# Attention in a fused fp32 transformer kernel: q and k projected once a sequence and masked for each group of heads

**Profiler page.** How to read it: one execution, slowest core, us unless ns; L and a number is a source line. 1 busy time by engine, 2 the same in 40 slices (tenths; PEclk the granted TensorE clock), 3 DMA queues, 4 the chain that set the end, 5 groups by cost and what they waited for, 6 DMA issues and landing times. The chain is left out here.

```text
span 1411.9 us, 35632 instructions
## 1 busy us (share of the span) xinstructions
PE 1304.2 (92%) x10556; PEld 1112.9 (79%) x10556; DVE 956.2 (68%) x4070; ACT 784.9 (56%) x1886; POOL 780.8 (55%) x1027
## 2 busy tenths in 40 slices
PE   7789999999786879999968999999999979999998
PEld 5567777777584668888857999999988867888887
DVE  5557777776595855565637877888878848556564
ACT  2267778777436424444425666676667644444443
POOL 2068777777434265555424566655678562444453
PEclk9989999999877989999989999999999989999999
DMA  5199930000113011222112222112122102222211
GB/s 154 38 273 272 271 102 0 0 0 2 52 59 112 22 61 30 31 30 29 26 21 58 50 53 50 50 46 50 48 60 56 45 24 66 51 28 31 31 29 16
DMA packets 102600, 85.68 MB, mean 61 GB/s; under 512 B 10503, under 2 KB 90089, under 8 KB 102202
## 3 DMA queue, kind: packets, MB, share of 16 engines
q1 hardware_dynamic: 83796, 65.90, 16.9%
q0 software_dynamic: 17280, 16.17, 6.5%
q10 hardware_dynamic: 1382, 1.83, 0.5%
HBM read 21.32 MB, written 45.78 MB: 48 GB/s over the span
## 5 line engine op out<-in xcount | busy, mean ns | idle before, releaser
L1990 POOL TENSOR_TENSOR attn_z<-attn_top,attn_z 128x256 f32<-128x256 f32 x256 | 156.0, 613 | 65.7 <-DVE attn_top L1937 63.8
L1937 DVE CUSTOM_DVE_ANT_0 attn_z<-banks,rel_bias 128x128 f32<-128x128 f32 (+1 forms) x512 | 149.6, 352 | 36.8 <-PE banks L2085 35.6
L2430 POOL TENSOR_TENSOR ret_rotated<-ret_twins 128x512 f32<-128x512 f32 x64 | 82.1, 1282 | 134.6 <-DVE ret_twins L2340 134.4
L2493 ACT ACTIVATE ret_normed<-banks,ret_head_shift,ret_head_rstd 128x128 f32<-128x128 f32 x256 | 96.3, 458 | 47.3 <-DVE ret_head_shift L2364 47.0
L2023 ACT ACTIVATE attn_prob<-banks 128x384 f32<-128x384 f32 x256 | 118.8, 491 | 6.7 <-PE banks L2095 1.9
L1011 DVE SCALAR_TENSOR_TENSOR moe_block_act<-banks,moe_block_weights,moe_block_gated 128x128 f32<-128x128 f32 x276 | 77.7, 344 | 64.2 <-ACT moe_block_gated L1066 39.4
L1556 DVE SCALAR_TENSOR_TENSOR moe_block_act<-banks,moe_block_weights,moe_block_gated 128x128 f32<-128x128 f32 x276 | 77.9, 344 | 63.1 <-ACT moe_block_gated L1650 38.8
L2095 PE MATMUL banks<-ident,attn_z 128*128 128x128 f32 x768 | 108.6, 277 | 1.0 <-ACT attn_prob L2023 0.7
L2095 PEld LDWEIGHTS banks<-ident,attn_z 128*128 128x128 f32 x768 | 84.0, 140 | 14.6 <-issue 14.4
L2525 PE MATMUL banks<-ret_x_hi,ret_hi 128*128 128x256 f32 x256 | 85.1, 333 | 1.9 <-ACT ret_gate L2486 1.0
L1603 POOL DMA_INDIRECT out<-moe_block_y,moe_taken x37 | 58.5, 1580 | 48.5 <-ACT moe_block_y L1660 41.1
(11 more groups left out here) (366 smaller groups left out, 4256.7 us busy)
## 6 DMA issues: line engine op xcount, KB each, us to landing
slots<-moe_pad SPq DMA_DIRECT2D x12, 2560.0 KB, 23.4
ret_twins<-ret_twins SPq DMA_DIRECT2D x256, 64.0 KB, 2.0
moe_stage<-in_moe_w SPq DMA_DIRECT2D x4, 576.0 KB, 5.7
bias_reversed<-scratch SPq DMA_DIRECT2D x1, 2048.0 KB, 9.7
y_rows<-moe_pad SPq DMA_DIRECT2D x1, 2048.0 KB, 8.8
back_of_seq<-y_rows SPq DMA_DIRECT2D x16, 128.0 KB, 2.3
out<-x_res SPq DMA_DIRECT2D x8, 256.0 KB, 2.3
ret_stage<-in_ret_w SPq DMA_DIRECT2D x16, 96.0 KB, 2.1
```

The costliest lines, as they stand in the source:

```text
L1937: last = dve.tensor_tensor_reduce(out=z[:, s, cols], in0=ps_s[:, i, cols], in1=bias, scale=1.0, scalar=-3.0e38, op0=ALU.add, op1=ALU.max, ...
L1990: pool.tensor_tensor(z[:, s, P:WIDTH], top[:, s, 1:2].to_broadcast([P, WIDTH - P]), z[:, s, P:WIDTH], ALU.subtract).then_inc(shifted1, 1)
L2430: pool.tensor_tensor(rotated[:, k % 2], twins[:, k % 2, 0], twins[:, k % 2, 1], ALU.add).then_inc(rotated_ready, 1)
L2493: last = act.activation(normed[:, r, i, :], ps_o[:, r, i * RET_V:(i + 1) * RET_V], ACT.Identity, bias=head_shift[:, r, i:i + 1], scale=hea ...
```

**Old kernel.**

- time, median of 3 (lowest): 1414.88 us (1412.97)
- the profiled execution: time, span: 1413.66 us, 1411.9 us
- TensorE busy, matmul (PE) / weight load (PEld): 1304.2 us (92%) / 1112.9 us (79%)
- VectorE (DVE) busy: 956.2 us (68%)
- ScalarE (ACT) busy: 784.9 us (56%)
- GpSimd (POOL) busy: 780.8 us (55%)
- mean granted TensorE clock: 0.965 of full speed

**Computes.**

```python
x = x + 0.5 * lora_ffn(layernorm(x))
x = x + attention(layernorm(x))
...
def attention(x, W_attn, b_attn, W_proj, b_proj, bias_table):
    B, T, C = x.shape              # 16, 256, 128
    H = bias_table.shape[1]        # 16 heads of D = 8
    D = C // H
    qkv = x @ W_attn + b_attn
    q, k, v = split(qkv, 3, axis=-1)      # each to B, H, T, D
    att = einsum('bhtd,bhsd->bhts', q, k) * (1.0 / sqrt(D))
    att = att + t5_rel_bias(bias_table, T)
    att = softmax(where(causal, att, -inf))
    y = einsum('bhts,bhsd->bhtd', att, v)
    return y.transpose(0, 2, 1, 3).reshape(B, T, C) @ W_proj + b_proj
```

**Modification.** q and k of a sequence are projected once for all 16 heads, each by one plain fp32 matmul with weights [128, 128] whose columns are reordered: row 32 i + 8 g + d of the result holds head 4 g + i. DVE copies q and adds the bias of k. For each group g ACT multiplies q by a per-partition scale that is zero outside of the group's rows, so the 32-row score matmuls against the unmasked k give one head each. The high and low parts of x and of the weights go, with the work that made them. DVE and POOL have a new order in a step, with layernorm and normalise at leads 14 and 13 instead of 11 and 10; TensorE and ACT keep theirs, with the projection of q and k in one step of four. In the opening the flip stands ahead of the router's matmuls.

```diff
--- before.py
+++ after.py
...
@@ -131,15 +131,9 @@
     def copy_flipped(self, act, n):
         if n == 0:
             act.wait_ge(self.attn_loaded, len(ATTENTION_LOADS) * 16)
-            act.mul(self.attn["q_bias"], self.attn["q_bias"], HEAD_D ** -0.5)
-            act.copy(flat(self.attn["qk_hi"]), flat(self.attn["qk_w"])).then_inc(self.qk_hi_done, 1)
+            act.mul(self.attn["q_bias"][:, :], self.attn["q_bias"][:, :], HEAD_D ** -0.5)
         act.wait_ge(self.flipped, n + 1)
         act.copy(flat(self.attn["rel_bias"])[:, n * 512:(n + 1) * 512], self.bank).then_inc(self.flip_copied, 1)
-
-    def split_qk(self, pool):
-        pool.wait_ge(self.qk_hi_done, 1)
-        pool.tensor_tensor(flat(self.attn["qk_lo"]), flat(self.attn["qk_w"]), flat(self.attn["qk_hi"]).bitcast(F32), ALU.subtract)
-
 
 FLIPS = 8
 
@@ -293,7 +287,7 @@
             if opening:
                 opening.set_half(pool)
             every_step(-4, GROUPS, U, [
-                (4, inverse_std)] + beside(pool, 1) + in_step(lambda n: opening.split_qk(pool), 1, 1))
+                (4, inverse_std)] + beside(pool, 1))
 
         @block.tensor
         def _(pe):
@@ -331,7 +325,7 @@
                 opening.spread_distances(pe)
             pe.wait_ge(ones_ready, 2)
             every_step(-4, GROUPS, U, [
-                (3, transpose_x), (1, transpose_om), (3, router_and_mid), (1, project)] + in_step(lambda n: opening.flip(pe, n), 0, FLIPS))
+                (3, transpose_x), (1, transpose_om)] + in_step(lambda n: opening.flip(pe, n), 0, FLIPS) + [(3, router_and_mid), (1, project)])
 
         @block.scalar
         def _(act):
@@ -1805,7 +1799,6 @@
     GU = 2
     U = GU * HEAD_GROUPS
     Z, PR = 8, 8
-    SCALE = HEAD_D ** -0.5
     with ExitStack() as ctx:
         def sb(name, shape, dt=F32):
             return ctx.enter_context(nc.sbuf_tensor(f"{tag}_{name}", shape, dt))
@@ -1821,9 +1814,9 @@
         rstd = sb("rstd", [P, GU, BATCH_TILES])
         xn = sb("xn", [P, BATCH_TILES, C])
         xnT = sb("xnT", [P, GU, T])
-        x_hi, x_lo = sb("x_hi", [P, GU, T], F32R), sb("x_lo", [P, GU, T], F32R)
         v_aug = sb("v_aug", [P, GU, BATCH_TILES, HEADS, 32])
-        qk = sb("qk", [P, 2, 2, T])
+        q_all, k_all = sb("q_all", [P, GU, T]), sb("k_all", [P, GU, T])
+        q_group = sb("q_group", [P, 2, T])
         z = sb("z", [P, Z, WIDTH])
         top = sb("top", [P, Z, BATCH_TILES])
         prob = sb("prob", [P, PR, WIDTH])
@@ -1839,16 +1832,14 @@
 
         stats_done, aggr_done, eps_added, rstd_done, xn_ready = (sem(n) for n in ("stats_done", "aggr_done", "eps_added", "rstd_done", "xn_ready"))
         xn_transposed, xnT_ready, v_projected, v_ready = (sem(n) for n in ("xn_transposed", "xnT_ready", "v_projected", "v_ready"))
-        qk_projected, qk_copied = sem("qk_projected"), sem("qk_copied")
+        qk_projected, qk_copied, group_ready = sem("qk_projected"), sem("qk_copied"), sem("group_ready")
         scores_ready, biased_done, shifted0, shifted1 = (sem(n) for n in ("scores_ready", "biased_done", "shifted0", "shifted1"))
         z_transposed, prob_ready, av_done, avT_ready, inv_done, y_ready = (sem(n) for n in ("z_transposed", "prob_ready", "av_done", "avT_ready", "inv_done", "y_ready"))
         heads_transposed = sem("heads_transposed")
-        x_hi_ready, x_split, x_biased = sem("x_hi_ready"), sem("x_split"), sem("x_biased")
+        x_biased = sem("x_biased")
         y_transposed, yT_ready, out_ready, x_updated = (sem(n) for n in ("y_transposed", "yT_ready", "out_ready", "x_updated"))
 
         block = ctx.enter_context(nc.Block(no_gpsimd_drain=True))
-
-        QUADS = BATCHES * HEAD_GROUPS
 
         def quad(it, k, back=0):
             return it * U + (k + 1 - back)
@@ -1927,6 +1918,13 @@
                                              w["v_bias"][:, :].rearrange("p (h d) -> p h d", d=HEAD_D), ALU.add)
                 last.then_inc(v_ready, 1)
 
+            def copy_qk(it, k):
+                p = k // HEAD_GROUPS % GU
+                dve.wait_ge(qk_projected, seq(it, k))
+                wait_free(dve, scores_ready, (it * GU + k // HEAD_GROUPS - 1) * HEAD_GROUPS)
+                dve.tensor_copy(q_all[:, p, :], ps_job[:, 0, :])
+                dve.tensor_scalar(k_all[:, p, :], ps_job[:, 1, :], w["k_bias"][:, 0:1], None, ALU.add).then_inc(qk_copied, 1)
+
             def bias_and_max(it, k, i):
                 h, s = k % HEAD_GROUPS * 4 + i, slot(k, i)
                 dve.wait_ge(scores_ready, quad(it, k))
@@ -1958,9 +1956,9 @@
                 dve.tensor_tensor(xs, ps_out, xs, ALU.add).then_inc(x_updated, 1)
 
             software_pipeline(dve, BATCHES // GU, U, [
-                (2, divide), (11, per_seq(0, layernorm)), (5, of_head(0, bias_and_max)), (5, of_head(1, bias_and_max)),
-                (1, per_seq(LAST, residual)), (8, per_seq(0, add_v_bias)), (10, per_seq(0, normalise)),
-                (5, of_head(2, bias_and_max)), (5, of_head(3, bias_and_max))])
+                (2, divide), (5, of_head(0, bias_and_max)), (5, of_head(1, bias_and_max)), (5, of_head(2, bias_and_max)), (5, of_head(3, bias_and_max)),
+                (8, per_seq(0, add_v_bias)), (7, per_seq(0, copy_qk)), (1, per_seq(LAST, residual)),
+                (14, per_seq(0, layernorm)), (13, per_seq(0, normalise))])
 
         @block.gpsimd
         def _(pool):
@@ -1972,12 +1970,8 @@
                 pool.wait_ge(eps_added, seq(it, k))
                 pool.tensor_tensor(rstd[:, p, :], var_eps[:, p, :], neg_half[:, 0:BATCH_TILES], ALU.pow).then_inc(rstd_done, 1)
 
-            def split_x(it, k):
-                p = k // HEAD_GROUPS % GU
+            def add_out_bias(it, k):
                 xs = x_seq(it, k)
-                pool.wait_ge(x_hi_ready, seq(it, k))
-                wait_free(pool, qk_projected, (it * GU + k // HEAD_GROUPS - 1) * HEAD_GROUPS)
-                pool.tensor_tensor(x_lo[:, p, :], xnT[:, p, :], x_hi[:, p, :].bitcast(F32), ALU.subtract).then_inc(x_split, 1)
                 pool.wait_ge(xn_ready, seq(it, k))
                 pool.tensor_tensor(xs, xs, w["proj_bias"][:, :].unsqueeze(1).to_broadcast([P, BATCH_TILES, C]), ALU.add).then_inc(x_biased, 1)
 
@@ -1991,25 +1985,24 @@
                                    z[:, s, P:WIDTH], ALU.subtract).then_inc(shifted1, 1)
 
             software_pipeline(pool, BATCHES // GU, U, [
-                (4, of_head(2, shift)), (4, of_head(3, shift)), (8, per_seq(0, split_x)), (5, of_head(0, shift)),
-                (5, of_head(1, shift)), (11, per_seq(0, inverse_std))])
+                (5, of_head(0, shift)), (5, of_head(1, shift)), (5, of_head(2, shift)), (5, of_head(3, shift)),
+                (8, per_seq(0, add_out_bias)), (14, per_seq(0, inverse_std))])
 
         @block.scalar
         def _(act):
             def copy_xT(it, k):
                 p = k // HEAD_GROUPS % GU
                 act.wait_ge(xn_transposed, seq(it, k))
+                wait_free(act, qk_projected, seq(it, k, 2))
                 act.copy(xnT[:, p, :], ps_x).then_inc(xnT_ready, 1)
-                wait_free(act, qk_projected, (it * GU + k // HEAD_GROUPS - 1) * HEAD_GROUPS)
-                act.copy(x_hi[:, p, :], ps_x).then_inc(x_hi_ready, 1)
-
-            def copy_qk(it, k):
-
-                r, hg = k % 2, k % HEAD_GROUPS
-                act.wait_ge(qk_projected, quad(it, k))
+
+            def take_group(it, k):
+
+                hg = k % HEAD_GROUPS
+                act.wait_ge(qk_copied, seq(it, k))
                 wait_free(act, scores_ready, quad(it, k, 2))
-                act.activation(qk[:, r, 0, :], ps_job[:, 0, :], ACT.Identity, bias=w["q_bias"][:, hg:hg + 1], scale=SCALE)
-                act.activation(qk[:, r, 1, :], ps_job[:, 1, :], ACT.Identity, bias=w["k_bias"][:, hg:hg + 1]).then_inc(qk_copied, 1)
+                act.activation(q_group[:, k % 2, :], q_all[:, k // HEAD_GROUPS % GU, :], ACT.Identity,
+                               bias=w["q_bias"][:, hg:hg + 1], scale=w["q_scale"][:, hg:hg + 1]).then_inc(group_ready, 1)
 
             def shift_tile0(it, k, i):
 
@@ -2034,50 +2027,37 @@
 
             software_pipeline(act, BATCHES // GU, U, [
                 (3, of_head(3, exponent)), (4, of_head(2, shift_tile0)), (9, per_seq(0, copy_xT)), (2, per_seq(LAST, copy_yT)),
-                (3, copy_avT), (4, of_head(0, exponent)), (4, of_head(1, exponent)), (7, copy_qk), (4, of_head(2, exponent)),
+                (3, copy_avT), (4, of_head(0, exponent)), (4, of_head(1, exponent)), (6, take_group), (4, of_head(2, exponent)),
                 (5, of_head(0, shift_tile0))])
 
         @block.tensor
         def _(pe):
             def transpose_x(it, k):
                 pe.wait_ge(xn_ready, seq(it, k))
-                wait_free(pe, qk_copied, (it * GU + k // HEAD_GROUPS) * HEAD_GROUPS - 2)
+                wait_free(pe, qk_copied, seq(it, k, 1))
+                wait_free(pe, x_updated, seq(it, k, 3))
                 for j in range(BATCH_TILES):
```

(58 more changed lines are left out.)

**After the run.** Faster: a run takes 1.0% less time than it did.

The changed kernel took 1394.79 us (median; lowest 1390.75) against 1412.17 us (lowest 1408.07) of the kernel before on the same chips: a ratio of 0.990 with a 95% interval of 0.9877 to 0.9923, 1% faster, or about 14 us. The two medians lie 17.4 us apart, which is at the edge of that interval. One of the 13 executions of the kernel before took 7027 us; that one is slow and the ratio, which is of fast executions, leaves it out. The execution whose profile is shown here is one of the longer ones, 1402.33 us, with a span of 1400.6 us.

What follows compares the result with a forecast made beforehand. It took TensorE as never resting in attention, but head 2's and 3's transposes as held by ACT's exponentials. 1414.9 - 6 - 2 - 5 gave about 1402 us, put at 1401 for a shorter attention start-up; range 1383 to 1412.

Steps and rivals of the forecast that it cites:

- The naive sum of 31 us: Attention, TensorE: 4 x 0.71 us of passes removed less 0.9 us added, 1.9 us a sequence, if all arrived.
- 0.4 us a sequence and 6 us in all: Attention: three steps without a projection gain 0.2 us each, the fourth loses 0.2 us; 6 us in 16 sequences.
- The separate 2 us for ACT: Attention: ACT loses two copies a step and gains one, freeing the fourth exponential earlier; 2 us added.
- The opening at 5 us: Opening: moved flip mostly ends TensorE's 0.65 us wait in about eight steps, and weight splitting goes; 5 us.
- DVE's copies fit its idle time: Attention: DVE's two new copies a sequence stand behind the four heads and should fit in its idle time.
- The strongest way to a slower kernel: Attention: DVE's copies and later v bias make TensorE wait about 1 us a sequence beyond the lost gap.
- The 1424 us named for this case: Whole kernel: forecast time if DVE's copies and later v bias delay TensorE and nothing is gained elsewhere.

**Why the prediction was right.**

It forecast 1401 us from 1414.9, a gain of 14 us; measured were 1394.79 us against 1412.17 us, a ratio of 0.990 (0.9877 to 0.9923), again about 14 us. The main cause of the outcome: the change takes 4 x 0.71 - 0.76 = 2.1 us of TensorE's work out of every four attention steps, but the steps fell only from 18.44 to 17.99 us, since the work stood in a place where TensorE otherwise waits for ACT's exponentials. The attention became 7.6 to 7.9 us shorter, and the opening 5.9 to 8.6 us, of which 5.1 to 5.4 us are the flip's new place.

**The naive sum of 31 us would not arrive: right, and shown.** The prediction said that head 2's transposes wait for head 0's exponential. With the old order and two of the six projection passes left, the distance from the transposes of heads 0 and 1 to those of heads 2 and 3 was 1.19 us, the same as in the changed kernel, which has nothing there in three steps of four; before it was 1.35 us on average. It is the sum of 0.58 us from transposes to exponential, 0.49 us of exponential and 0.12 us to the next transposes. With exponentials cut to a third of their columns (0.49 to 0.26 us) it was 0.98 us and the whole kernel took 1384.31 us, in two executions; with GpSimd's subtraction shortened from 0.61 to 0.40 us, though the profile names GpSimd for part of this wait, it stayed at 1.19 us. And with the output projection, the transposes of x and the projection of v moved into the wait, four steps fell to 16.64 us and the kernel to 1375.61 us, ratio 0.978 (0.9736 to 0.9824). The Trainium skill's page Perfetto Trace Analysis, section Optimization Strategy, says that a gap which repeats steadily on the engine that should be saturated can mean too little SBUF or PSUM for the next tile. The traces fit this: the gap is 0.55 us in every step without a projection, and two PSUM banks hold the transposed scores of four heads. No run gave them a third bank.

**0.4 us a sequence and 6 us in all: right in size, partly by luck, as two small errors cancel.** Measured were 0.45 us a sequence, 7 us in 16, and 7.6 to 7.9 us for the whole stage, against 8 us forecast for attention with ACT's share. The three steps without a projection were to gain 0.2 us each and gained 0.16, since the forecast read the old distance from one step with 1.39 us, where the average is 1.35. The step of the projection was to lose 0.2 us and lost 0.02 at most: its two fp32 products hold TensorE for 0.76 us (186.80 to 187.56) and not 0.9, about as long as the six passes, 0.71 us. So 3 x 0.16 - 0.02, about 0.46 us, stands for 3 x 0.2 - 0.2 = 0.4. The separate 2 us for ACT, whose fourth exponential would come earlier, were not shown by themselves, and what more than 7 us the attention gave has no cause shown: taking the masking of q out from between the exponentials left four steps at 17.99 us.

**The opening at 5 us: right direction, a little small.** The forecast let TensorE's 0.65 us wait for the transposed x mostly go in eight steps. In the kernel before with the flip alone moved, the wait fell to 0.24 us, a step of the opening from 5.09 to 4.60 us, and the attention started at 59.1 us, where two traces of the kernel before have 63.8 and 66.8. With the flip put back in the changed kernel a step was 5.09 us again and the start 63.3 us instead of 57.9 to 58.2. By that comparison the flip gives 5.1 to 5.4 us of the term of 5 us, and the whole opening gave 5.9 to 8.6 us. That the splitting of the weights, which went too, gives anything is not shown: 63.3 us with it gone and the flip put back lies within 0.5 us of one of the two starts before.

**DVE's copies fit its idle time: right.** The strongest way to a slower kernel was that they would make TensorE wait about 1 us a sequence. Between 100 and 320 us the list of the changed kernel's waits has 0.3 us in which TensorE waits for DVE. With the old order on DVE and GpSimd four steps took 18.14 us and the kernel 1395.5 us, so even that order cost 0.15 us a sequence. That is still a third of the 0.45 us gained, and the forecast had no term for the order. The 1424 us named for this case do not follow from its words: 1 us in each of 16 sequences on 1414.9 us is 1431 us, and 1425 us if the 6 us of the attention are kept.

**Not foreseen: the second feed-forward.** It took 57.4 and 66.2 us in two executions of the changed kernel, and 56.1 to 67.8 us over all kernels here: 8.8 us between two executions of one kernel, against a gain of 14 us. Only the comparison of many runs shows the 1%; the first pair of traces, 1411.9 and 1400.6 us, would have given 11 us. At an equal mean clock, 0.966 to 0.967, the kernels lie about 15 us apart. The changed kernel had a mean clock of 0.957 or less in 5 of 14 executions and the kernel before in 1 of 49; whether the change causes this is open.

**What to carry to other kernels.**

An engine that is busy all the time can still be in a place where its work hides another engine's latency: before taking work out, look at what the next instruction waits for, here the exponentials that free two PSUM banks, and count only the part beyond that. When the work goes, put other work of the same engine there; the same instructions in another place brought the ratio to the kernel before from 0.990 to 0.978 here. When a wait depends on several semaphores, test the engine that the profile names by shortening its instruction before believing the name.

**What was unexpected of the hardware.**

TensorE's granted clock in the second feed-forward differs between executions of one kernel. In both traces of the changed kernel it fell to 0.5, the lower level of 1.2 GHz, shortly before TensorE stood still for 5.1 us between the stages: in the second trace it was 0.50 over 2 us in which TensorE still worked for 1.06 us. The stage took 66.2 us at a mean of 0.54, in which TensorE was busy for 55.64 us, or 57.4 us at a mean of 0.70 and 43.86 us busy, with the same kernel and the same 256 matmuls. The clock rose to 1.0 at about 423 us in one and at about 385 us in the other (until about 402), and TensorE had been busy nearly without a break since about 378 us in both. In a third trace, with 24 matmuls added at the beginning of the stage, the clock fell under them, was 1.0 for about 7 us and then 0.51 for 40 us in which TensorE was busy for 37.89 us; the stage took 67.8 us and the kernel 1402.91 us. The Trainium skill's page TensorE: Matmul & The Clock Gate, Part 1, has sustained activity bring the full clock back; in this stretch it did not for 40 us, and the measurement decides. The same page also warns that the recorded clock is not always to be trusted and has been seen stuck low, at a quarter, for a long time. Here it is at half and real: the busy time of the same matmuls and the length of the stage follow it.
